# The residual is kept in y, and the second normalized product is added to it by accumulating DMAs

## The edit

The internal tensor `xmid` is gone: the residual is stored into `y` itself. ScalarE's pass over the residual is gone. VectorE now writes the normalized product, scale and both biases applied, back into `mo` as bf16, and GpSimd issues a DMA for each half that adds it to what `y` holds (bf16 source in SBUF, f32 destination in HBM). These DMAs come last in GpSimd's program, behind all weight loads.

```diff
--- before.py
+++ after.py
@@ -53,7 +53,6 @@
     i_id = nc.dram_tensor("ident", [128, 128], BF16, kind="ExternalInput").ap()
     i_g = nc.dram_tensor("gmat", [128, 128], BF16, kind="ExternalInput").ap()
     i_tw = nc.dram_tensor("tiew", [1, 4], F32, kind="ExternalInput").ap()
-    d_xmid = nc.dram_tensor("xmid", [T, D], F32, kind="Internal").ap()
     o_y = nc.dram_tensor("y", [T, D], F32, kind="ExternalOutput").ap()
 
     with ExitStack() as st:
@@ -109,7 +108,6 @@
         d_w = [sem("d_w%d" % n) for n in range(RING)]
         d_xr = [sem("d_xr%d" % n) for n in range(4)]
         d_xm = [sem("d_xm%d" % n) for n in range(4)]
-        d_xf = [sem("d_xf%d" % n) for n in range(4)]
         d_y = [sem("d_y%d" % n) for n in range(4)]
         v_k = sem("v_k")
         v_bn = sem("v_bn")
@@ -135,7 +133,6 @@
         a_sd4 = sem("a_sd4")
         a_sq3 = sem("a_sq3")
         a_ev = sem("a_ev")
-        a_xc = sem("a_xc")
         t_tr = sem("t_tr")
         t_g = sem("t_g")
         t_mm = sem("t_mm")
@@ -192,31 +189,9 @@
                     e.dma_start(out=xhalf(i, h),
                                 in_=i_x[i * 128:(i + 1) * 128, h * HALF:(h + 1) * HALF]).then_inc(d_xr[s], 16)
 
-            def load_xmid(i):
-                for h in range(2):
-                    s = (i % 2) * 2 + h
-                    e.wait_ge(d_xm[s], 16 * (i // 2 + 1))
-                    if i < 2:
-                        e.wait_ge(v_n3, 2 * (i + 6) + h + 1)
-                        e.wait_ge(a_sq3, 2 * (i + 6) + h + 1)
-                        e.wait_ge(d_xm[s], 16 * 4)
-                    else:
-                        e.wait_ge(d_y[s], 16 * (i // 2))
-                    e.dma_start(out=xhalf(i, h),
-                                in_=d_xmid[i * 128:(i + 1) * 128, h * HALF:(h + 1) * HALF]).then_inc(d_xf[s], 16)
-
-            load_xmid(0)
-            load_xmid(1)
-            for i in range(TC):
-                for h in range(2):
-                    e.wait_ge(v_y, 2 * i + h + 1)
-                    e.dma_start(out=o_y[i * 128:(i + 1) * 128, h * HALF:(h + 1) * HALF],
-                                in_=xhalf(i, h)).then_inc(d_y[(i % 2) * 2 + h], 16)
-                if i + 2 < TC:
-                    load_xmid(i + 2)
             for s in range(4):
+                e.wait_ge(d_xm[s], 16 * 4)
                 e.wait_ge(d_y[s], 16 * 4)
-                e.wait_ge(d_xm[s], 16 * 4)
 
         def gpsimd_prog(e):
             def load_w(t, c):
@@ -261,6 +236,13 @@
                     load_bias(t - 1)
                 if t - JN >= 3:
                     load_bb(t - JN)
+            for i in range(TC):
+                for h in range(2):
+                    s = (i % 2) * 2 + h
+                    e.wait_ge(d_xm[s], 16 * (i // 2 + 1))
+                    e.wait_ge(v_y, 2 * i + h + 1)
+                    e.dma_start(out=o_y[i * 128:(i + 1) * 128, h * HALF:(h + 1) * HALF],
+                                in_=mohalf(i, h), accum_op=ALU.add).then_inc(d_y[s], 16)
 
         def tensor_prog(e):
             def transposes(n, src, groups):
@@ -533,10 +515,10 @@
                 e.tensor_add(s[:, 5:6], rq4[:, 2 * i + 1:2 * i + 2], rq2[:, 2 * i + 1:2 * i + 2]).then_inc(v_s4, 1)
 
             def final(i):
+                e.wait_ge(v_s4, 8 * i + 8)
                 for h in range(2):
-                    e.wait_ge(a_xc, 2 * i + h + 1)
-                    e.scalar_tensor_tensor(out=xhalf(i, h), in0=mohalf(i, h), scalar=rq4[:, 2 * i:2 * i + 1],
-                                           in1=xhalf(i, h), op0=ALU.mult, op1=ALU.add).then_inc(v_y, 1)
+                    e.tensor_scalar(out=mohalf(i, h), in0=mohalf(i, h), scalar1=rq4[:, 2 * i:2 * i + 1],
+                                    scalar2=st4[:, (i % 2) * 6 + 5:(i % 2) * 6 + 6], op0=ALU.mult, op1=ALU.add).then_inc(v_y, 1)
 
             e.memset(epsv[:, :], 1e-5).then_inc(v_k, 1)
             e.memset(zfm[:, :], 0.0).then_inc(v_k, 1)
@@ -633,7 +615,7 @@
             def sq3(i, h):
                 n = (i % 2) * 2 + h
                 e.wait_ge(v_res, 2 * i + h + 1)
-                e.dma_start(out=d_xmid[i * 128:(i + 1) * 128, h * HALF:(h + 1) * HALF],
+                e.dma_start(out=o_y[i * 128:(i + 1) * 128, h * HALF:(h + 1) * HALF],
                             in_=xhalf(i, h)).then_inc(d_xm[n], 16)
                 if i >= 2:
                     e.wait_ge(v_s3, 7 * (i - 1))
@@ -655,10 +637,6 @@
             def close(i):
                 s = st4[:, (i % 2) * 6:(i % 2 + 1) * 6]
                 sqrt(v_s4, 8 * i + 5, s[:, 4:5], s[:, 3:4], a_sd4)
-                e.wait_ge(v_s4, 8 * i + 8)
-                for h in range(2):
-                    e.wait_ge(d_xf[(i % 2) * 2 + h], 16 * (i // 2 + 1))
-                    e.activation(xhalf(i, h), xhalf(i, h), AF.Identity, bias=s[:, 5:6], scale=1.0).then_inc(a_xc, 1)
 
             e.dma_start(out=ebias_b[:, :], in_=i_eb.broadcast_to([128, 4])).then_inc(d_eb[0], 16)
             e.dma_start(out=tiew_b[:, :], in_=i_tw.broadcast_to([128, 4])).then_inc(d_eb[1], 16)
```

## The program it belongs to

```python
def _layernorm(x, axis=-1, eps=1e-5):
    m = jnp.mean(x, axis=axis, keepdims=True)
    v = jnp.var(x, axis=axis, keepdims=True)
    return (x - m) / jnp.sqrt(v + eps)

# data (1, 8192, 4096) f32; weight, W_up (4096, 4096); mask in 32 x 32 blocks
def attn(x):                                  # block-masked linear layer
    return einsum('bsk,nk->bsn', x, weight * block_mask) + bias
def ffn(x):                                   # W_up, and a rank-8 update of the top-1 expert of 4
    base = einsum('bth,oh->bto', x, W_up)
    top1 = argmax(x_flat @ gate_w.T + expert_bias, axis=-1)
    return base + lora(x_flat, lora_A, lora_B, top1)

x = x + _layernorm(attn(_layernorm(x)))
x = x + _layernorm(ffn(_layernorm(x)))
```

## The kernel as it stood

| | before |
|---|---|
| time, median of 3 runs | 1153.68 us (1153.57 to 1155.41) |
| the profiled execution: time, span of its slowest core | 1149.96 us, 1148.2 us |
| spans of the cores | 1126.7 to 1148.2 us |
| mean granted TensorE clock of the cores | 0.942 to 0.970 |
| busy, of the span: PE, DVE, ACT, POOL | 86%, 46%, 29%, 7% |
| HBM read, written | 254.94 MB, 33.55 MB |

### One profiled run, no edit

How to read it: one execution, slowest core, us unless ns; L and a number is a source line. 1 busy time by engine, 2 the same in 40 slices (tenths; PEclk the granted TensorE clock), 3 DMA queues, 4 the chain that set the end, 5 groups by cost and what they waited for, 6 DMA issues and landing times.

```text
span 1148.2 us, 22947 instructions; the slowest of 8 cores (1126.7 to 1148.2 us)
## 1 busy us (share of the span) xinstructions
PE 987.1 (86%) x9160; PEld 872.0 (76%) x9160; DVE 527.5 (46%) x836; ACT 332.1 (29%) x921; POOL 85.5 (7%) x165
## 2 busy tenths in 40 slices
PE   0325799999999999999766889899999999999880
PEld 0324688888888888888655778788888888888770
DVE  4654877777777777776662552000000000004443
ACT  2855111111111111111533655222222222224443
POOL 0001000000111100000000000200000000000000
PEclk9856999999999999999887989999999999999895
DMA  7999689999999999996996754973333333335898
GB/s 241 299 295 236 179 194 229 235 231 227 212 242 227 224 226 226 222 231 152 255 290 173 270 212 181 144 146 74 74 74 74 74 74 74 74 74 147 258 311 326
DMA packets 43065, 221.27 MB, mean 193 GB/s; under 512 B 5456, under 2 KB 8016, under 8 KB 24528
## 3 DMA queue, kind: packets, MB, share of 16 engines
q0 software_dynamic: 21648, 68.72, 36.5%
q1 hardware_dynamic: 18720, 134.29, 35.7%
q10 hardware_dynamic: 2592, 16.78, 3.5%
HBM read 254.94 MB, written 33.55 MB: 251 GB/s over the span
## 4 chain that ended last, share of the span: by engine, by line
PE 67%; DMA 20%; DVE 5%; issue 4%; ACT 2%; SPq 1%; POOL 0%; DVEq 0%; ACTq 0%; POOLq 0%
PE pm L287 63%; DMA y<-stage 6%; DMA mo<-x 5%; DMA wr<-bu 5%; DMA biasb<-bias 3%; DMA stage<-x 2%; PE pt L273 2%; DVE bnst L399 1%; PE pm L335 1%; DVE psj L414 1%; DVE stage L538 1%; DMA stage<-xmid 1%; ACT fm L615 1%; ACT stage L661 1%; DVE stage L472 0%
## 5 line engine op out<-in xcount | busy, mean ns | idle before, releaser
L287 PE MATMUL pm<-wr,fm 128*128 128x256 bf16 x8192 | 933.3, 276 | 23.3 <-DMA wr<-bu 15.3
L287 PEld LDWEIGHTS pm<-wr,fm 128*128 128x128 bf16 x8192 | 803.8, 99 | 126.1 <-issue 25.3
L623 ACT ACTIVATE junk<-mo 128x256 bf16<-128x256 bf16 x128 | 53.3, 416 | 376.3 <-DVE mo L435 376.3
L527 DVE TENSOR_REDUCE st<-acc_s 128x1 f32<-128x16 f32 x8 | 1.3, 163 | 325.9 <-ACT junk L652 325.9
L427 DVE TENSOR_TENSOR wr<-wr,bm 128x2048 bf16<-128x2048 bf16 x64 | 146.7, 2292 | 7.0 <-DVE bm L423 0.5
L414 DVE TENSOR_REDUCE psj<-stage 128x64 bf16<-128x2048 int32 x64 | 146.0, 2281 | 0.2
L646 ACT ACTIVATE mo<-pm 128x256 bf16<-128x256 f32 x128 | 49.0, 383 | 306.1 <-PE pm L335 306.1
L273 PE MATMUL pt<-identb,wr 128*128 128x128 bf16 x256 | 28.4, 291 | 79.2 <-ACT fm L615 54.0
L435 DVE SCALAR_TENSOR_TENSOR mo<-pm,biasb 128x256 bf16<-128x256 f32 x128 | 54.2, 424 | 87.5 <-PE pm L287 85.1
L273 PEld LDWEIGHTS pt<-identb,wr 128*128 128x128 bf16 x256 | 23.1, 131 | 84.0 <-issue 82.2
L227 POOL DMA_DIRECT2D wr<-bu x64 | 34.3, 546 | 499.3 <-PE pm L335 407.0
(11 more groups left out here) (51 smaller groups left out, 284.3 us busy)
## 6 DMA issues: line engine op xcount, KB each, us to landing
stage<-mw SPq DMA_DIRECT2D x64, 1024.0 KB, 11.6
wr<-bw POOLq DMA_DIRECT2D x64, 512.0 KB, 13.4
wr<-bu POOLq DMA_DIRECT2D x64, 512.0 KB, 9.9
mo<-x SPq DMA_DIRECT2D x16, 1024.0 KB, 23.7
stage<-x SPq DMA_DIRECT2D x16, 1024.0 KB, 11.9
xmid<-stage ACTq DMA_DIRECT2D x16, 1024.0 KB, 12.5
stage<-xmid SPq DMA_DIRECT2D x16, 1024.0 KB, 7.2
y<-stage SPq DMA_DIRECT2D x16, 1024.0 KB, 11.2
```

Of the source, the lines that this page charges most:

```text
L287: ins = e.matmul(bank[:, 0:NS], fm[:, k * 1024 + i * 128:k * 1024 + (i + 1) * 128], slot(4 * t + c)[:, u * NS:(u + 1) * NS], start=(k == 0 ...
L623: e.activation(junk[:, :], moblk(j, i), AF.Square, accum_out=accq(j, i)).then_inc(a_q, 1)
```

## On the chip

Run time stayed within half a per cent, up by 0.5%.

| | before | after |
|---|---|---|
| time, median of 20 runs each, side by side | 1155.02 us | 1160.45 us |
| ratio, 95% interval | | 1.005 (1.0035 to 1.0066) |
| profiled execution: time, span of its slowest core | 1149.96, 1148.2 us | 1156.0, 1154.4 us |
| HBM read, written | 254.94, 33.55 MB | 238.16, 33.55 MB |
| first close to end of span, mean of 8 cores | 100.8 us | 107.7 us |

The change makes the kernel slower by half a per cent, some 5 us. "First close" is the start of the first sum over `acc_s` (the row sums of the second product) for row block 0, read from each core's timeline; "last close" is the same sum for row block 7.

The account below looks back on a forecast made before the run. Transfers were taken to bound the last hundred microseconds: HBM traffic gave an end at 1148 us, reads with TensorE 1126. The forecast lay between, nearer to traffic, 9 us less: 1145 us, range 1127 to 1178.

Parts of the forecast that it names:

- transfers bound the tail, and TensorE gets its waits back: In the last hundred microseconds, transfers and not TensorE set the pace; TensorE regains about 8 us of standing still.
- The sum by traffic: Accumulations at the end read and write 33.5 MB in HBM; at 329 GB/s 102 us, end at 1148, no gain.
- The sum by reads: Accumulations at the end paced by SBUF and HBM reads, 25.2 MB in 69 us; TensorE ends at 1126, gain 22.
- to lay the likeliest case between the two bounds: For the kernel's end, a middle between 1148 and 1126, nearer to HBM traffic: 9 us less, 1145.
- The way to the slower side: At the end, addition halves accumulating transfers' pace, over 7 us per 1 MB: end 1170, time 1175; chance of slower 0.33.

## Looking back

### Why the prediction was wrong

It was wrong in the direction: 1145 us, faster than before, was forecast, and the kernel takes 1160.45 us, 0.5% more than before. The value lies inside the stated range of 1127 to 1178 us, but by luck: the upper part of the range was there for another mechanism than the one that acts.

**The main cause.** From the first close of a row block (the start of its second norm) to the end, some hundred microseconds called the tail here, the changed kernel is bound by the HBM traffic that two neighbouring cores share: 152 GB/s of accumulation each while both run, 280 GB/s for one alone. The change removes an engine pass and the waits around it, but not one byte of that tail: an accumulation reads and writes 1 MB per half in HBM, as the load and the store did. And it adds bytes to the tail. The kernel before loaded four of its sixteen residual halves, 4.2 MB, into free buffers some 360 us early; an accumulation can read its destination only when the sum is made. Beside a kernel before of 1150.63 us, a version of the changed kernel that left out the addition, and with it the reads, took 1126.95 us (ratio 0.981), one that accumulated into SBUF 1130.79 us (0.984), and one that replaced each accumulation by an independent store and load of as many HBM bytes 1154.53 us (1.0041, close to the change's 1.005). So the time follows the HBM bytes, not the additions.

**The step "transfers bound the tail, and TensorE gets its waits back".** Right. The prediction gave TensorE 8 us of standing still and some 4 of clock; from the first close to the last it takes 68.5 us after and 81.3 before, 12.8 less. None of it reaches the end, since the queues run full for most of another 36 us after GpSimd first issues for the last row block.

**The sum by traffic.** Right in its bytes, mis-sized in its rate. It took 33.5 MB at 329 GB/s, 102 us, and so an end at 1148 us. The rate came from the last stretch of core 2 of the kernel before, whose neighbour core 3 had ended at 1130.3 us. While both cores accumulate, each gets 2 x 152 = 304 GB/s: 33.5 MB take 110 us, and from the same start at 1046 us the end would be at 1156 us, near the 1154.4 us of the slowest core. The cores of a pair are some 12 us apart, so each has the memory alone for a while, at 2 x 280 = 560 GB/s. Counted from the first accumulation that each issues, that gives for cores 4 and 5 11.7 us alone (6.6 MB), 92.7 us together at 608 GB/s (56.3 MB) and 11.8 us alone (6.6 MB), 69.5 MB where 67.1 MB were to be moved, which closes within 4%.

**The sum by reads.** The other bound took 25.2 MB read at 365 GB/s, 69 us, from the casting loads, and let TensorE set the end at 1126 us. The DMA engines do keep such a pace: with the destination in SBUF they wrote about 270 GB/s, for which they read about 405 (an estimate: the destination, and the source of half its size). With the destination in HBM they wrote 152 in the tail, so HBM is the tighter limit and this bound never acted.

**The step that failed was to lay the likeliest case between the two bounds**, at 9 us less than before. Two limits on the same stretch are not averaged; the later one holds. The prediction's own traffic bound ended at 1148 us, no gain, and only the choice of a middle made 9 us of gain of it. With 304 GB/s in place of 329, the same bound ends 8 us behind the kernel before.

**What was not seen at all:** that the 33.5 MB of HBM traffic in the new tail stand against 29.4 MB in the old. Delaying those early loads in the kernel before cost 0.49% (interval 0.20 to 0.78) and lengthened its tail by 5.4 us; giving them back to the changed kernel, by finishing the first two row blocks the old way, shortened its tail by 5.8 us, all of it behind the last close, and brought the ratio to 1.001 (0.9992 to 1.0028). So giving them back takes away the whole measured slowdown. The delay agrees in size, but a longer wait for the late loads would have cost as much, so it does not show traffic by itself. The early loads are worth 5 to 6 us, and not the 14 us that 4.2 MB take at 304 GB/s. With them back, the queue has idle time early in the tail (0.55 busy in one stretch of 10 us), since the first two row blocks close 9 us apart and each leaves only 2.1 MB to be stored; that this accounts for the whole difference is an estimate and was not isolated. The rest of the change, the addition in the DMA engines in place of ScalarE's pass and of the loads, is worth nothing that was measured.

**The way to the slower side** that the prediction named was an addition that halves the engines' pace, over 7 us per MB. The 152 GB/s are 6.9 us per 1.05 MB, near that number, but the cause is the neighbour: alone the same transfer runs at 280 GB/s, and with the destination in SBUF both cores hold about 270.

The Trainium skill ("HBM Reference", Specifications) gives a pair of cores one memory of some 716 GB/s, and about 425 GB/s to a core that streams alone. The runs agree with both in kind: 654 GB/s for two cores that load and store at once, 9% below the stated figure (683 in the last 10 us that both ran), 608 GB/s with accumulations, and 417 GB/s for one core alone.

### What to carry to other kernels

Before taking engine work off a stretch, count its HBM bytes before and after, with the accumulation's hidden read of its destination, and divide by the rate that a core has while its neighbour runs too, never by a rate read where the neighbour has ended. An accumulating store saves bytes only if the load that it replaces had to be done then; a load that was already done early is lost by it. Where two bounds are worked out for one stretch, forecast the later one.

### What the hardware showed that was not expected

- An accumulating DMA (bf16 in SBUF added to f32) wrote 280 GB/s into HBM with the neighbour idle, 152 GB/s with the neighbour doing the same, and about 270 GB/s into SBUF in seven cores at once (268 to 277 from 1050 to 1060 us; the eighth had less to do and wrote 221).
- Two neighbours drew 608 GB/s of HBM traffic with it, the read of the destination counted in, 7% less than the 654 GB/s of separate loads and stores.
- GpSimd needs 0.85 us to issue an accumulation and 0.53 us for the plain store of the same shape. The last issue of the changed kernel's core 5 was held for 16.41 us, most likely by a full queue: with the destination in SBUF, where nothing piles up, none was held. It cost nothing, as the DMA engines were busy all the time. These are issues of that core (start us, us). The second fence has two issues of the plain store, from core 6 of the version without the addition:

```profile
1107.72 1.73 POOL L244 DMA_DIRECT2D y<-mo  x2 [9.04 <-DVE mo L520]
1118.51 0.85 POOL L244 DMA_DIRECT2D y<-mo  x1 [9.06 <-DVE mo L520]
1135.78 0.85 POOL L244 DMA_DIRECT2D y<-mo  x1 [16.41 <-issue]
```

```profile
1118.28 0.53 POOL L244 DMA_DIRECT2D y<-mo  x1 [9.37 <-DVE mo L520]
1118.98 0.53 POOL L244 DMA_DIRECT2D y<-mo  x1 [0.18 <-issue]
```

- VectorE's scaling in place, bf16 to bf16, took two halves in 1.54 us by the timeline, against 2.35 us for each half of the pass that adds to the f32 residual in the kernel before:

```profile
1048.56 1.54 DVE L520 TENSOR_SCALAR mo<-mo,rq,st 128x2048 bf16<-128x2048 bf16 x2
```
